# Expert FFN kernel: eager weight chunks beside the row traffic, all six first gathers together, PSUM bits set earlier

## The chip, the cores and the metric

One core of a Trainium2 chip runs the whole program. The metric is the device time of one launch in microseconds (us); each figure shown for the kernel is a median over runs. Five engines work side by side: TensorE (PE in the profile), VectorE (DVE), ScalarE (ACT), GpSimd (POOL) and SyncE (SP). The first three and POOL compute; SP, ACT and POOL also issue DMAs, each on a queue of its own (q1, q10 and q0 in the profile).

## What is computed

```python
# x: (2, 1024, 256); cond_8: (2, 8); 8 experts; D = 256, H = 1024
w_bot = einsum('bg,got->bot', cond_8, cond_weight * mask)       # one 256x256 matrix per batch entry
xf    = einsum('bnt,bot->bno', x, w_bot) + cond_bias            # 2048 rows of 256
top1  = argmax(xf @ gate_w.T + gate_b)                          # one of 8 experts for each row
y     = relu(xf @ w1[e].T + b1[e]) @ w2[e].T + b2[e]            # with e = top1 of the row
out   = x + y
```

## The kernel before

**Prologue.** SP loads the conditioning weights, `xT`, and then the expert weights: 8 experts of 4 chunks of 512 KB (`load_chunk`, L328), two chunks for w1 and two for w2. DVE and POOL build `wbot`; PE turns it, computes the gate's logits and then 16 blocks of 128 conditioned rows (`rows(t)`, L816). ACT moves each block to `xf` (L497). Stores take `xf` to a DRAM tensor `both_rows` (2048 rows of 2 KB; the left half is the conditioned row, the right half the input row for the residual). The stores move 1 KB pieces, in four parts (`STORES`: blocks 0 to 5, 6 to 10, 11 to 13, 14 and 15; semaphores `rows_stored`). ACT also issues one 2 MB copy DRAM to DRAM of the input rows into the right half (L489).

**Routing.** DVE works out from the logits which expert each row goes to, gives each row a slot so that a tile of 128 slots holds rows of one expert, and PE sums the token numbers by slot (L878, 16 small matmuls, which wait for one DVE operation each). DVE writes `tok_of_slot` and signals `routed`; after some 20 small operations more it signals `experts_known` with a plan for each tile.

**Main loop.** 21 tiles of 128 slots are used with these inputs. POOL gathers the rows of a tile from `both_rows` (`gather(i)`, L425, an indirect DMA of 128 rows of 2 KB) into one of six buffers (`RING`), and scatters the result rows (`scatter(i)`, L430). PE transposes a tile (`turn_x`, L897), runs layer 1 (48 matmuls, L909) and layer 2 of the tile before (24 matmuls, L925): its order is `turn_x(i+1)`, `layer1(i)`, `layer2(i-1)`. Values are split into a high and a low half in 16 bits. For x, ACT makes the high half (`x_hi`, L516) and DVE the low one (`x_lo`, L730); for h, ACT `h_hi` (L539) and DVE `h_lo` (L738). ACT seeds the PSUM banks of h with b1 (`seed_h`, L524) and that of y with b2 (`seed_y`, L531), and DVE copies w1 of a tile to a fixed place (`w1_copy`, L712) and writes the result (`y_out`, L743). The weight chunks are split likewise: `high(n)` on ACT (L476, later `high_late`, L505) and `low(n)` on DVE (L622, later `low_late`, L628). Chunks 0 to 6 are split ahead of the loop, 0 to 2 of them on POOL (L415, L417); the loop splits two or so in a tile. Splitting a chunk reads its raw place and writes a place four chunks before it, so `high_late(0)` needs `low(3)` done.

All order within an engine is written out by hand. Before the loop, SP is held at these points:

```python
            for n in range(len(STORES)):
                store_rows(n)            # waits for rows_ready, then the DMA
            for q in range(CPE):
                confirm(q, LOADED // CPE)
            sp.wait_ge(x_in[1], 16)      # gather 1 has landed
```

Chunks 0 to 7 (`LOADED`) are loaded before that, four of them outstanding at any time; chunks 8 to 31 after it, two outstanding. POOL's order is

```python
            for i in range(GATHERED):    # 4
                gather(i)
            pool.wait_ge(experts_known, 1)
            for i in range(SLOT_TILES):
                gather(i + GATHERED)
                scatter(i)
```

and `gather(0)` waits for all four `rows_stored`, for `routed` and for the 2 MB copy. PE, after the token sums, runs 20 matmuls that keep its clock up (`keep_clock_up`, L844), then 6 matmuls over PSUM banks 1 to 6 that set their accumulate bits (L886, `primed`; later seeds are added to by matmuls with start=False). The bank of h is seeded by ACT (`seed_h(0)`) only after that.

Of the kernel before, what the change touches and what calls it, by code (L numbers as in the profile page):

```python
# [36 lines left out]
P = 128  # L37
B, S, D = 2, 1024, 256
E, H, G = 8, 1024, 8
TOK = B * S  # L40
TT = TOK // P
# [4 lines left out]
ST = SLOT_TILES + 1  # L46
# [4 lines left out]
CPE = 2 * CPL  # L51
CHUNKS = E * CPE
AHEAD = 4
POOL_SPLITS = 3
LOADED = 2 * CPE
EARLY = 7
PER_TILE = 2

WSCALE = 64.0
RING = 6  # L60
GATHERED = 4
HALF = KH * P // 2
SURE = TOK // P
LOOPS = (SURE - 2) // RING
# [1 line left out]
STORES = ((0, 6), (6, 11), (11, 14), (14, 16))  # L66
# [8 lines left out]
def build(nc, x_t, x_rows, cond_y, cond_w, cond_mask, cond_bias, gate_t, gate_b, w_all, b1, b2, out):  # L75
    both_rows = nc.dram_tensor("both_rows", [TOK, 2 * D], F32, kind="Internal").ap()
    with ExitStack() as ctx:
# [29 lines left out]
        xf = stage[:, 0:TT * D].rearrange("p (t n) -> p t n", n=D)  # L107
# [29 lines left out]
        b2_all = sb("b2_all", [P, E, D])  # L137
# [12 lines left out]
        ones_h = sb("ones_h", [P, P], BF16)  # L150
# [35 lines left out]
        psum = ctx.enter_context(nc.psum_tensor("psum", [P, 8, 512], F32))  # L186
# [4 lines left out]
        ps_gate_bias = psum[:, 7, 0:1]  # L191
        ps_logits_t = [psum[:, 5 + b, 0:XC] for b in range(B)]
        ps_logits = psum[:, 3, 0:TT * EP]
        ps_count, ps_tok = psum[:, 1, 0:E * TT], psum[:, 2, 0:2 * ST]
        ps_rows = [psum[:, 4 + n, 0:D] for n in range(4)]
        ps_h = [[psum[:, 1 + 2 * n + q, :] for q in range(2)] for n in range(2)]
        ps_y = [psum[:, 5 + n, 0:D] for n in range(2)]
# [89 lines left out]
        def if_used(eng, used, i, work):  # L287

            if not isinstance(i, int) or i < SURE:
                work()  # L290
            elif i < SLOT_TILES:
                with eng.If(used > i):
                    work()
                with eng.Else():
                    eng.nop()
# [18 lines left out]
        @block.sync  # L314
        def _(sp):

            sp.dma_start(y_all[:, :], cond_y.partition_broadcast(P)).then_inc(ld_y, 16)
            for n in range(4):
                sp.dma_start(condw[:, 2 * n:2 * n + 2, :], cond_w[n]).then_inc(ld_cw[n], 16)
                if n == 0:  # L320
                    sp.dma_start(mask, cond_mask).then_inc(ld_mask, 16)

            for b in range(B):
                sp.dma_start(xT[:, :, b * S:(b + 1) * S], x_t[:, :, b * S:(b + 1) * S]).then_inc(ld_x[b], 16)

            def load_chunk(e, q):
                src = w_all[bass.ds(e, 1), :, q * CH:(q + 1) * CH].rearrange("o p n -> (o p) n")
                sp.dma_start(place32(e * CPE + q + AHEAD), src).then_inc(ld_chunk[q], 16)  # L328

            def confirm(q, turn):  # L330

                sp.wait_ge(ld_chunk[q], 16 * turn)
                sp.sem_inc(landed, 1)

            def store_rows(n):

                t, end = STORES[n]
                sp.wait_ge(rows_ready, end)
                sp.dma_start(both_rows[t * P:end * P, 0:D].rearrange("(t p) d -> p t d", p=P),
                             xf[:, t:end, :]).then_inc(rows_stored[n], 16)  # L340

            for q in range(CPE):
                load_chunk(0, q)
            for e in range(1, LOADED // CPE):
                for q in range(CPE):
                    confirm(q, e)
                    load_chunk(e, q)

            for n in range(len(STORES)):
                store_rows(n)  # L350
            for q in range(CPE):
                confirm(q, LOADED // CPE)

            sp.wait_ge(x_in[1], 16)
            sp.wait_ge(wbot0_ready, 1)
            sp.wait_ge(wbot1_ready, 1)
            sp.wait_ge(rows_ps, TT)
            for n in range(len(STORES)):
                sp.wait_ge(rows_stored[n], 16)
            load_chunk(LOADED // CPE, 0)  # L360
            load_chunk(LOADED // CPE, 1)
            sp.dma_start(b2_all[:, :, :], b2.partition_broadcast(P)).then_inc(ld_b2, 16)
            with sp.Fori(LOADED // CPE, E - 1) as e:
                for q in range(CPE):
                    confirm(q, e + 1)
                    load_chunk(e + (q + 2) // CPE, (q + 2) % CPE)
            for q in range(CPE):
                confirm(q, E)
                if q + 2 < CPE:
                    load_chunk(E - 1, q + 2)  # L370

        @block.gpsimd
        def _(pool):
# [48 lines left out]
            def gather(i):  # L422
                if i >= RING:
                    pool.wait_ge(stored[i % RING], 16 * (i // RING))
                g.indirect_dma_start(rows_in[:, i % RING, :], None, both_rows, token(i),  # L425
                                     bounds_check=TOK - 1, oob_is_err=False).then_inc(x_in[i % RING], 16)

            def scatter(i):
                pool.wait_ge(y_ready, i + 1)
                g.indirect_dma_start(out, token(i), res[:, i % RING, :], None,  # L430
                                     bounds_check=TOK - 1, oob_is_err=False).then_inc(stored[i % RING], 16)
# [3 lines left out]
                pool.wait_ge(rows_stored[n], 16)  # L435
            pool.wait_ge(routed, 1)
            pool.wait_ge(x_stored, 16)
            for i in range(GATHERED):
                gather(i)
            pool.wait_ge(experts_known, 1)  # L440
            used = load_used(pool)
            for i in range(SLOT_TILES):
                if_used(pool, used, i + GATHERED, lambda: gather(i + GATHERED))
                if_used(pool, used, i, lambda: scatter(i))
            for i in range(SURE - RING, SLOT_TILES):
                if_used(pool, used, i, lambda: pool.wait_ge(stored[i % RING], 16 * (i // RING + 1)))

        @block.scalar
        def _(act):
# [22 lines left out]
            def high(n):  # L472
                act.wait_ge(landed, n + 1)
                if n >= AHEAD:
                    act.wait_ge(lo_pool, n - AHEAD + 1)
                a.mul(hi_of(n), place32(n + AHEAD), WSCALE).then_inc(hi_ready, 1)  # L476
# [15 lines left out]
            high(1)  # L492


            for t in range(TT):
                act.wait_ge(rows_ps, t + 1)
                a.mul(xf[:, t, :], ps_rows[t % 4], 1.0 / WSCALE).then_inc(rows_ready, 1)  # L497
                if t in HIGH_AFTER:
                    high(B + HIGH_AFTER.index(t))

            def high_late(m):

# [8 lines left out]
            def x_hi(i, b):  # L511
                act.wait_ge(xT_ps, i + 1)
                if late(i, 2):
                    act.wait_ge(h_ps, 2 * i - 2)
                for k in range(KD):
                    last = a.activation(xs[:, b, 0, k * P:(k + 1) * P], ps_xT[b][:, k * P:(k + 1) * P], ACT.Identity,  # L516
                                        bias=bias_col[:, k:k + 1])
                last.then_inc(xhi_ready, 1)

            def seed_h(i, b, e):  # L520

                if late(i, 2):
                    act.wait_ge(hlo_ready, 2 * i - 2)
                a.mul(psum[:, 1 + 2 * b:3 + 2 * b, :].rearrange("p q (c n) -> p (q c) n", n=P),  # L524
                      b1_col[:, bass.ds(e * KH, KH)].unsqueeze(2).to_broadcast([P, KH, P]), WSCALE).then_inc(h_seeded, 1)
# [16 lines left out]
            plan = Plan(act, -1)  # L542
            act.wait_ge(ld_b1, 16)
            act.wait_ge(primed, 1)
            seed_h(0, 0, plan.next_expert)
            x_hi(0, 0)
            split_chunks(act, high_late, 0, plan.goal)
            split_chunks(act, high_late, plan.goal, plan.next_goal)

# [14 lines left out]
        def _(dve):  # L564
# [55 lines left out]
            def low(n):  # L620
                dve.wait_ge(hi_ready, n + 1)
                v.scalar_tensor_tensor(lo_of(n), place32(n + AHEAD), WSCALE, hi_of(n),  # L622
                                       ALU.mult, ALU.subtract).then_inc(lo_late, 1)
# [128 lines left out]
                w1_into(0, 0)  # L752
            with dve.Else():
                dve.nop()
            low(POOL_SPLITS)
            low(POOL_SPLITS + 1)
            x_lo(0, 0)
            for n in range(POOL_SPLITS + 2, EARLY):
                low(n)
            for n in range(FIRST_STORES, len(STORES)):  # L760
                dve.wait_ge(rows_stored[n], 16)
# [22 lines left out]
        def _(pe):  # L784
# [56 lines left out]
            def keep_clock_up(n):  # L841

                for _ in range(n):
                    t_.matmul(psum[:, 6, :], ones_h[:, :], ones_h[:, :].unsqueeze(1).to_broadcast([P, 4, P]),  # L844
                              start=True, stop=True)
# [27 lines left out]
            for t in range(RANKS_AFTER, TT):  # L873
                rows(t)

            for t in range(TT):
                pe.wait_ge(tok_rhs_ready, t + 2)
                last = t_.matmul(ps_tok, oh_slot[:, t, :], tok_rhs[:, t, :], start=(t == 0), stop=(t == TT - 1))  # L878
# [1 line left out]


            pe.wait_ge(routed, 1)
            pe.wait_ge(rows_ready, TT)
            keep_clock_up(20)
            for bank in range(1, 7):
                last = t_.matmul(psum[:, bank, :], ones_h[:, :], ones_h[:, :].unsqueeze(1).to_broadcast([P, 4, P]),  # L886
                                 start=True, stop=True)
            last.then_inc(primed, 1)
            pe.wait_ge(experts_known, 1)


# [89 lines left out]
```

## Time and profile before

| what | value |
|---|---|
| time, median of 3 runs | 191.87 us (191.32 to 192.1) |
| profiled execution | 192.64 us, of which the profile's span is 190.8 us |
| PE busy | 159.0 us (83%) |
| DVE busy | 128.7 us (67%) |
| ACT busy | 107.7 us (56%) |
| POOL busy | 77.5 us (41%) |
| DMA moved | 33.26 MB, mean 174 GB/s |
| mean granted TensorE clock | 0.953 of full |

A granted clock of 1.00 is 2.4 GHz, 0.50 is 1.2 GHz. The prologue ends, and the first layer 1 begins, at 56.85 us; the last matmul ends near 183 us. All times of the rows below are us from the start of the span.

### The profile page before, as it was taken

Reading aid. Unit: us, or ns where it says so; the run is one execution under the profiler, and the core shown is the slowest. Engines: PE = TensorE matmul, PEld = TensorE weight load, DVE = VectorE, ACT = ScalarE, POOL = GpSimd, SP = SyncE. Lnnn points to the kernel's source line nnn. Section 1 sums busy time; section 2 is a strip of 40 time slices with the busy share of each in tenths; the row PEclk is TensorE's granted clock in tenths of the full one; section 3 lists DMA queues with packets and bytes.
Section 4 is the critical chain, followed back from the end, with each engine's and each line's share of the span. In section 5 each row is a group of like instructions: output and inputs, shape, how many; then the busy total and the mean of one; then the engine's idle time right before and its main releaser. Section 6 shows DMA issues by size and latency. Waiting matters only on the chain.

```text
span 190.8 us, 6163 instructions
## 1 busy us (share of the span) xinstructions
PE 159.0 (83%) x1768; PEld 135.5 (71%) x1769; DVE 128.7 (67%) x228; ACT 107.7 (56%) x188; POOL 77.5 (41%) x72
## 2 busy tenths in 40 slices
PE   0084999937959999999998968999999999999730
PEld 0024758824439999898997958999999998888620
DVE  0399488998589889999997983787662442552200
ACT  0710784781048798888989666597664355561100
POOL 2196499920760005554334551464323244222120
PEclk9999999995796999999999996999999999999995
DMA  4999979570389677766886796102222221101000
GB/s 106 361 414 410 405 249 349 192 249 0 110 236 404 234 221 210 249 204 214 290 259 197 220 301 211 35 27 82 82 57 86 61 63 47 38 15 47 3 30 3
DMA packets 13753, 33.26 MB, mean 174 GB/s; under 512 B 2587, under 2 KB 6811, under 8 KB 13600
## 3 DMA queue, kind: packets, MB, share of 16 engines
q1 hardware_dynamic: 8272, 24.39, 36.9%
q0 software_dynamic: 2688, 6.30, 10.8%
q10 hardware_dynamic: 2768, 2.26, 3.8%
q8 instruction: 13, 0.21, 0.5%
q14 instruction: 12, 0.10, 0.2%
HBM read 30.06 MB, written 6.95 MB: 194 GB/s over the span
## 4 chain that ended last, share of the span: by engine, by line
PE 43%; DMA 6%; issue 4%; POOL 2%; DVEq 2%; DVE 2%; ACT 1%; ACTq 1%; POOLq 0%
PE psum L925 21%; PE psum L909 20%; DMA rows_in<-both_rows,tok_of_slot 6%; PE psum L897 2%; POOL out L430 2%; ACT wsp L505 1%; DVE rows_in L743 1%; DVE hT L738 1%; DVEq L270 1%; ACT hT L539 0%; ACTq L505 0%; DVEq L628 0%; DVEq L280 0%; DVE xs L730 0%; ACTq L281 0%
## 5 line engine op out<-in xcount | busy, mean ns | idle before, releaser
L909 PE MATMUL psum<-xs,stage 128*128 128x128 f16 x1008 | 62.6, 224 | 2.3 <-DVE xs L730 2.2
L909 PEld LDWEIGHTS psum<-xs,stage 128*128 128x128 f16 x1008 | 60.6, 101 | 3.6 <-issue 3.2
L925 PE MATMUL psum<-wsp,hT 128*128 x504 | 58.6, 273 | 1.5 <-issue 1.2
L430 POOL DMA_INDIRECT out<-rows_in,tok_of_slot x21 | 23.8, 1133 | 80.3 <-DVE rows_in L743 71.5
L925 PEld LDWEIGHTS psum<-wsp,hT 128*128 128x128 f16 x504 | 47.2, 98 | 8.6 <-issue 2.5
L738 DVE SCALAR_TENSOR_TENSOR hT<-psum,hT 128x512 f16<-128x512 f32 x42 | 27.1, 685 | 13.4 <-ACT hT L539 13.3
L425 POOL DMA_INDIRECT rows_in<-both_rows,tok_of_slot x21 | 27.3, 1300 | 14.8 <-issue 14.8
L628 DVE SCALAR_TENSOR_TENSOR wsp<-wsp x25 | 29.5, 1221 | 3.8 <-ACT wsp L505 3.3
L524 ACT ACTIVATE psum<-b_col 128x1024 f32 x21 | 21.4, 1020 | 18.4 <-PE psum L886 11.0
L505 ACT ACTIVATE wsp<-wsp x25 | 25.2, 1051 | 3.7 <-issue 2.6
L539 ACT ACTIVATE hT<-psum 128x512 f16<-128x512 f32 x42 | 22.6, 585 | 4.9 <-PE psum L909 4.9
L516 ACT ACTIVATE xs<-psum,bias_col 128x128 f16<-128x128 f32 x42 | 13.1, 364 | 19.7 <-PE psum L897 19.2
L730 DVE SCALAR_TENSOR_TENSOR xs<-psum,bias_col,xs 128x128 f16<-128x128 f32 x42 | 12.7, 345 | 13.1 <-ACT xs L516 12.3
L844 PE MATMUL psum<-ones_h 128*128 128x512 bf16 x30 | 10.5, 525 | 11.0 <-DMA wsp<-cond_w 10.2
L712 DVE COPY stage<-wsp 128x4096 f16 (+1 forms) x11 | 13.5, 1223 | 5.1 <-issue 3.6
L844 PEld LDWEIGHTS psum<-ones_h 128*128 128x128 bf16 x30 | 3.6, 124 | 16.3 <-issue 14.2
L743 DVE SCALAR_TENSOR_TENSOR rows_in<-psum,rows_in 128x256 f32<-128x256 f32 x21 | 8.7, 416 | 6.5 <-PE psum L925 6.5
L816 PE MATMUL psum<-stage,wsp 128*128 128x256 f16 x96 | 11.5, 282 | 0.0
L897 PE MATMUL psum<-ident,rows_in 128*128 128x128 f32 x42 | 8.4, 286 | 3.1 <-DMA rows_in<-both_rows,tok_of_slot 3.1
L816 PEld LDWEIGHTS psum<-stage,wsp 128*128 128x128 f16 x96 | 9.8, 102 | 1.5
L583 DVE SCALAR_TENSOR_TENSOR stage<-wsp,y_all,stage 128x512 f32<-128x512 f32 x7 | 7.9, 1134 | 1.8 <-DMA wsp<-cond_w 1.6
L409 POOL TENSOR_TENSOR wsp<-wsp 128x1024 f16<-128x1024 f32 x3 | 7.3, 2458 | 4.4 <-ACT wsp L466 4.4
(109 smaller groups left out, 117.7 us busy)
## 6 DMA issues: line engine op xcount, KB each, us to landing
wsp<-w_all SPq DMA_DIRECT2D x32, 512.0 KB, 5.1
wsp<-cond_w SPq DMA_DIRECT2D x4, 512.0 KB, 7.0
wsp<-x_t SPq DMA_DIRECT2D x2, 1024.0 KB, 11.0
both_rows<-x_rows ACTq DMA_DIRECT2D x1, 2048.0 KB, 8.4
b_all<-b SPq DMA_DIRECT2D x1, 1024.0 KB, 9.0
both_rows<-stage SPq DMA_DIRECT2D x1, 768.0 KB, 3.8
both_rows<-stage SPq DMA_DIRECT2D x1, 640.0 KB, 3.3
both_rows<-stage SPq DMA_DIRECT2D x1, 384.0 KB, 2.9
```

Of the source, the lines that this page charges most:

```text
L425: g.indirect_dma_start(rows_in[:, i % RING, :], None, both_rows, token(i), bounds_check=TOK - 1, oob_is_err=False).then_inc(x_in[i % RING] ...
L430: g.indirect_dma_start(out, token(i), res[:, i % RING, :], None, bounds_check=TOK - 1, oob_is_err=False).then_inc(stored[i % RING], 16)
L505: a.mul(hi_of(m + EARLY), place32(m + EARLY + AHEAD), WSCALE).then_inc(hi_ready, 1)
L524: a.mul(psum[:, 1 + 2 * b:3 + 2 * b, :].rearrange("p q (c n) -> p (q c) n", n=P), b1_col[:, bass.ds(e * KH, KH)].unsqueeze(2).to_broadcast ...
L539: a.activation(hT[:, b, 0, q * HALF:(q + 1) * HALF], ps_h[b][q], ACT.Relu).then_inc(hhi_ready, 1)
L628: v.scalar_tensor_tensor(lo_of(m + EARLY), place32(m + EARLY + AHEAD), WSCALE, hi_of(m + EARLY), ALU.mult, ALU.subtract).then_inc(lo_late, 1)
L712: v.tensor_copy(w1s[:, b, :], wsp[:, bass.ds(expert * (CPE * 2 * CH), CPL * 2 * CH)]).then_inc(w1_ready, 1)
L738: v.scalar_tensor_tensor(hT[:, b, 1, q * HALF:(q + 1) * HALF], ps_h[b][q], 0.0, hT[:, b, 0, q * HALF:(q + 1) * HALF], ALU.max, ALU.subtrac ...
L816: last = t_.matmul(ps_rows[t % 4], x16[:, xp, k, t * P:(t + 1) * P], w_t[:, b, wp, k * D:(k + 1) * D], start=(k + xp + wp == 0), stop=(k = ...
L844: t_.matmul(psum[:, 6, :], ones_h[:, :], ones_h[:, :].unsqueeze(1).to_broadcast([P, 4, P]), start=True, stop=True)
L909: last = t_.matmul(o, w1s[:, b, w:w + P], xs[:, b, xp, k * P:(k + 1) * P], start=False, stop=(c % 4 == 3 and k == KD - 1 and wp == 1), ski ...
L925: last = t_.matmul(ps_y[b], hT[:, b, hp, c * P:(c + 1) * P], w, start=False, stop=(c == KH - 1 and w is low), skip_group_check=True)
```

## The change

- `LOADED` goes from 8 to 20 chunks: SP loads chunks 8 to 19 directly behind 0 to 7, four outstanding, then `b2_all` (a broadcast of 1 MB into SBUF), before its waits. From then on it loads chunks 20 to 31 as before.
- `store_rows` goes from SP's queue to ACT's, each store behind the block that completes it, and so behind the 2 MB copy.
- POOL issues six gathers instead of four before `experts_known`; then `scatter(i)`, and behind it `gather(i + 5)` from i = 1.
- PE's 6 matmuls that set the accumulate bits move ahead of the token sums; 12 matmuls keep the clock up instead of 20. Two PSUM regions (`ps_count`, `ps_tok`) move to banks 0 and 7 for that.
- ACT: `x_hi(0)` goes ahead of `seed_h(0)`. DVE: `x_lo(0)` goes ahead of `low(3)` and `low(4)`.

```diff
-LOADED = 2 * CPE
+LOADED = 5 * CPE
-GATHERED = 4
-        ps_count, ps_tok = psum[:, 1, 0:E * TT], psum[:, 2, 0:2 * ST]
+        ps_count, ps_tok = psum[:, 0, E * TT:2 * E * TT], psum[:, 7, 0:2 * ST]
@@ sync
-            def store_rows(n):
-                t, end = STORES[n]
-                sp.wait_ge(rows_ready, end)
-                sp.dma_start(both_rows[...], xf[:, t:end, :]).then_inc(rows_stored[n], 16)
-            for n in range(len(STORES)):
-                store_rows(n)
+            sp.dma_start(b2_all[:, :, :], b2.partition_broadcast(P)).then_inc(ld_b2, 16)
             for q in range(CPE):
                 confirm(q, LOADED // CPE)
...
-            sp.dma_start(b2_all[:, :, :], b2.partition_broadcast(P)).then_inc(ld_b2, 16)
@@ gpsimd
-            for i in range(GATHERED):
+            for i in range(RING):
                 gather(i)
...
-                if_used(pool, used, i + GATHERED, lambda: gather(i + GATHERED))
                 if_used(pool, used, i, lambda: scatter(i))
+                if i >= 1:
+                    if_used(pool, used, i + RING - 1, lambda: gather(i + RING - 1))
@@ scalar
+            def store_rows(n):
+                t, end = STORES[n]
+                act.wait_ge(rows_ready, end)
+                act.dma_start(both_rows[...], xf[:, t:end, :]).then_inc(rows_stored[n], 16)
...
+                for n, (_, end) in enumerate(STORES):
+                    if t + 1 == end:
+                        store_rows(n)
...
+            x_hi(0, 0)
             seed_h(0, 0, plan.next_expert)
-            x_hi(0, 0)
@@ vector
-            low(POOL_SPLITS)
-            low(POOL_SPLITS + 1)
             x_lo(0, 0)
-            for n in range(POOL_SPLITS + 2, EARLY):
+            for n in range(POOL_SPLITS, EARLY):
                 low(n)
@@ tensor
+            pe.wait_ge(rows_ready, TT)
+            for bank in range(1, 7):
+                last = t_.matmul(psum[:, bank, :], ones_h[...], ..., start=True, stop=True)
+            last.then_inc(primed, 1)
             for t in range(TT):
                 pe.wait_ge(tok_rhs_ready, t + 2)
...
-            pe.wait_ge(rows_ready, TT)
-            keep_clock_up(20)
-            for bank in range(1, 7):
-                last = t_.matmul(psum[:, bank, :], ones_h[...], ..., start=True, stop=True)
-            last.then_inc(primed, 1)
+            keep_clock_up(12)
```

## Rows read from the trace of the kernel before

**Rows 1.** The chain that ended last: start, us, what.
```profile
73.38 4.94 DMA rows_in<-both_rows,tok_of_slot
...
108.28 6.80 DMA rows_in<-both_rows,tok_of_slot
...
115.81 3.95 PE psum L909 x48
...
122.60 2.68 PE psum L909 x48
```

**Rows 2.** Timeline of PE, main loop: start, us, line, operation.
```profile
56.85 4.47 PE L909 MATMUL psum<-xs,stage 128*128 128x128 f16 x48 [2.22 <-DVE xs L730]
61.38 2.84 PE L909 MATMUL psum<-xs,stage 128*128 128x128 f16 x48
64.20 2.79 PE L925 MATMUL psum<-wsp,hT 128*128 x24
...
101.37 0.43 PE L897 MATMUL psum<-ident,rows_in 128*128 128x128 f32 x2 [0.55 <-DMA rows_in<-both_rows,tok_of_slot]
...
115.12 0.69 PE L897 MATMUL psum<-ident,rows_in 128*128 128x128 f32 x2 [2.33 <-DMA rows_in<-both_rows,tok_of_slot]
```

**Rows 3.** Stretches: length, busy us of PE, PEld, DVE, ACT, POOL; clock, DMA share, GB/s.
```profile
107.00:115.10 8.10, 5.79 (x76) 5.16 (x74) 6.73 (x11) 4.83 (x8) 5.23 (x4) 0.99 0.81 252
115.10:122.20 7.10, 7.08 (x74) 6.75 (x75) 4.58 (x7) 4.82 (x8) 2.99 (x2) 0.77 0.41 138
133.40:155.50 22.10, 22.10 (x298) 20.86 (x297) 11.09 (x22) 11.73 (x24) 8.17 (x8) 1.00 0.24 68
```

**Rows 4.** Timeline of POOL: gathers (L425) and scatters (L430).
```profile
47.85 1.24 POOL L425 DMA_INDIRECT rows_in<-both_rows,tok_of_slot  x1 [8.67 <-issue]
...
106.77 1.20 POOL L430 DMA_INDIRECT out<-rows_in,tok_of_slot  x1 [4.27 <-DVE rows_in L743]
108.28 2.03 POOL L425 DMA_INDIRECT rows_in<-both_rows,tok_of_slot  x1 [0.30 <-issue]
```

**Rows 5.** DMA by queue, 14 to 24 us: packets, MB, share of 16 engines.
```profile
q1 hardware_dynamic: 1110, 4.08, 102.8%
```

**Rows 6.** The same, 27 to 34 us (q10) and 34 to 43 us (q1).
```profile
q10 hardware_dynamic: 2038, 2.07, 88.6%
q1 hardware_dynamic: 2111, 2.10, 69.6%
```

**Rows 7.** The same, 4 to 8.5 us, both queues with work.
```profile
q1 hardware_dynamic: 470, 1.47, 84.3%
q10 hardware_dynamic: 546, 0.03, 8.3%
```

**Rows 8.** The same, 57 to 62 us: gathers on q0 beside chunks on q1.
```profile
q1 hardware_dynamic: 298, 1.61, 79.5%
q0 software_dynamic: 149, 0.39, 20.1%
```

**Rows 9.** One gather from issue to landing: issued at 52.01, at 132.01.
```profile
DMA to landing us min/median/max: 7.8/7.8/7.8
DMA to landing us min/median/max: 3.5/3.5/3.5
```

**Rows 10.** Timeline of DVE and ACT around tile 0 and tile 1.
```profile
51.73 1.23 DVE L712 COPY stage<-wsp 128x4096 f16<-128x4096 f16 x1 [2.13 <-issue]
56.14 0.61 DVE L730 SCALAR_TENSOR_TENSOR xs<-psum,bias_col,xs 128x128 f16<-128x128 f32 x2 [0.91 <-ACT xs L516]
56.67 2.35 DVE L622 SCALAR_TENSOR_TENSOR wsp<-wsp 128x1024 f16<-128x1024 f32 x2
60.47 0.60 DVE L730 SCALAR_TENSOR_TENSOR xs<-psum,bias_col,xs 128x128 f16<-128x128 f32 x2
63.26 1.28 DVE L738 SCALAR_TENSOR_TENSOR hT<-psum,hT 128x512 f16<-128x512 f32 x2
...
54.54 1.03 ACT L524 ACTIVATE psum<-b_col 128x1024 f32 x1 [11.01 <-PE psum L886]
```

**Rows 11.** Timeline of PE ahead of tile 0.
```profile
46.82 6.09 PE L844 MATMUL psum<-ones_h 128*128 128x512 bf16 x20 [0.73 <-DVE tok_of_slot L683]
54.04 0.60 PE L897 MATMUL psum<-ident,rows_in 128*128 128x128 f32 x4
```

More of the change, by code:

```diff
@@ L333, in confirm @@
                 sp.sem_inc(landed, 1)
-            def store_rows(n):
-                t, end = STORES[n]
-                sp.wait_ge(rows_ready, end)
-                sp.dma_start(both_rows[t * P:end * P, 0:D].rearrange("(t p) d -> p t d", p=P),
-                             xf[:, t:end, :]).then_inc(rows_stored[n], 16)
             for q in range(CPE):
@@ L492, in _ @@
             high(1)
+            def store_rows(n):
+                t, end = STORES[n]
+                act.wait_ge(rows_ready, end)
+                act.dma_start(both_rows[t * P:end * P, 0:D].rearrange("(t p) d -> p t d", p=P),
+                              xf[:, t:end, :]).then_inc(rows_stored[n], 16)
             for t in range(TT):
@@ L874, in _ @@
                 rows(t)
+            pe.wait_ge(rows_ready, TT)
+            for bank in range(1, 7):
+                last = t_.matmul(psum[:, bank, :], ones_h[:, :], ones_h[:, :].unsqueeze(1).to_broadcast([P, 4, P]),
+                                 start=True, stop=True)
+            last.then_inc(primed, 1)
             for t in range(TT):
@@ L882, in _ @@
             pe.wait_ge(routed, 1)
-            pe.wait_ge(rows_ready, TT)
-            keep_clock_up(20)
-            for bank in range(1, 7):
-                last = t_.matmul(psum[:, bank, :], ones_h[:, :], ones_h[:, :].unsqueeze(1).to_broadcast([P, 4, P]),
-                                 start=True, stop=True)
-            last.then_inc(primed, 1)
+            keep_clock_up(12)
             pe.wait_ge(experts_known, 1)
```

## Prediction

> **What bounds the kernel now.** I read the chain that ended last first, then PE's timeline beside it, then the DMA shares by stretch. From tile 1 on PE is the bound. In the quiet stretch from 133.4 us it is busy all of 22.10 us for four tiles, 5.53 us each [rows 3]. The chain leaves PE in the loop for gathers: at 73.38 us (tile 5), and at 108.28 us, where the gather of tile 11 takes 6.80 us [rows 1]. PE stands idle 0.55 us for tile 9 and 2.33 us for tile 11 [rows 2], and behind the second gap layer 1 takes 3.95 us where it takes 2.68 us later [rows 1], because the mean granted clock of 115.1 to 122.2 us is 0.77, a mixture of the levels 1.2 and 2.4 GHz [rows 3]. Over the two stretches that hold the gap and its slow tile PE spends 8.10 + 7.10 = 15.20 us [rows 3] for two tiles that need 11.06: 4.1 us lost. Tile 9's gap with what surrounds it (0.6) and a wait of 0.4 us for tile 5 bring this to **5.1 us** that the loop can win. Ahead of the loop, the path to the first layer 2 (64.20 us [rows 2]) is routing, keep-up and priming matmuls to 54 us, `seed_h(0)` at 54.54, `x_hi(0)`, `x_lo(0)`, layer 1 of tile 0 at 56.85, slow (4.47 us) after 2.22 us idle [rows 2, 10, 11].
>
> **The loop: what the change gives.** The words "five tiles ahead" change less than they say. Before, `gather(j)` stands behind `scatter(j-5)` in POOL's order; after, for j of 6 and more, it does so too. Tile 11's gather is issued 1.5 us after `scatter(6)` starts [rows 4] in both. Only gathers 4 and 5 move, and gather 5 alone was late: 0.4 us. What cures tiles 9 and 11 is the other edit: chunks 8 to 19 no longer share the engines with them. Issued amid chunk loads, a gather lands in 7.8 us at worst of those that I compare, in a quiet stretch in 3.5 [rows 9]; 108.28 + 3.5 to 4.2 is 111.8 to 112.5, and PE comes free at about 112.6. DVE, though nearly full from 70 to 110 us, is some 2 us ahead of what PE needs. So I take the whole 5.1 us, with 4.5 as the other end (tile 11 just late, as its gather follows DVE's pace, not PE's). With 12 chunks left, two outstanding, the late loads end some 34 us after they start, near 95 us, before tile 11.
>
> **The prologue: what it costs in DMA time.** The engines' work is conserved, so I add it. A chunk is 0.524 MB; q1 alone moves 4.08 MB in 10 us [rows 5], so 12 chunks (6.29 MB) take 15.4 us and `b2_all` 2.6 us. The 2 MB copy took 0.886 x 7 = 6.2 us of engine time and the four stores 0.696 x 9 = 6.3 us [rows 6]. The old chunks 4 to 7 end at about 26.1 us. Then 26.1 + 6.2 + 6.3 + 15.4 + 2.6 = 56.6 us until all is through; if the 1 KB pieces move at the full 0.41 MB/us when mixed with large ones, 11.5 MB takes 28 us: 54.1 us. Before, the engines are free at 43 us and `gather(0)` starts at 47.85 [rows 4]. So 6 to 9 us of backlog stands there at the moment when the gathers want to start; the idle DMA time of the old prologue (some 9 us) covers only half of the added load. b2 and the chunks themselves are waited for by no one early; the stores and the gathers are.
>
> **Who is served last?** The stores now stand on ACT's queue behind the 2 MB copy. While both hardware queues had work at the start, q10 moved 546 pieces and q1 470 [rows 7]: close to one piece of the one for one of the other, whatever their size. Here ACT's pieces are 1 KB and SP's 4 KB, so ACT's queue gets a quarter of the time. From 27.8 us, when the copy's data start, SP has about 85 pieces per engine left and ACT 256: SP is through by about 46 us and b2 by 49, and the rest of the copy and the stores come last. The last store then lands at 54.1 to 56.6 us; I take the middle, **55.4 us**. [...]
>
> **From the last store to layer 2.** Before, `gather(0)` starts 1.1 us after its release (`routed` at 46.75) and lands in 3.5. Now 55.4 + 1.1 + 3.5 = 60.0 us: call the landing G. Turning takes 0.3 to 0.6, `x_hi` 0.6, `x_lo` 0.6: `x_lo(0)` ends at G + 2.0. `seed_h(0)`, 1.03 us [rows 10], now comes behind `x_hi(0)`, so layer 1 starts at G + 2.5; seeded first it would be G + 2.1, a loss of 0.4. Priming ahead of the token sums costs nothing: PE idles from 39.7 to 43.4, 6 matmuls of 0.21 fit. It takes 1.5 us off the old path, but only if rows are there by then; so do the 8 matmuls fewer (12 end at 46.82 + 8 x 0.43 + 4 x 0.21 = 51.1, from 20 in 6.09 [rows 11]). After that PE now idles until G, so layer 1 of tile 0 stays slow as before.
>
> DVE has a cost here. `low(3)` and `low(4)`, 2.35 us, filled its wait for `x_lo(0)`; now all four `low`s stand behind it, in front of `w1_copy(1)` and `x_lo(1)`. Before, 60.47 + 0.60 - 56.75 = 4.3 us lie between the ends of `x_lo(0)` and `x_lo(1)` [rows 10]; now 4.3 + 2.35 = 6.7. Then layer 1 of tile 1 starts at G + 8.8. Two late `low`s (2.35) and the first half of `h_lo(0)` (0.64) [rows 10] put the first layer 2 at G + 11.7; if the idle before tile 1 (1.9 us) drops the clock again, at G + 13.0. Middle G + 12.35 = 72.35 us against 64.20: **8.15 us later**. ACT's issues (0.4 us each, four) lie in its waits for PE between blocks. In sum 8.15 - 5.1 = +3.05 us on the profiled execution's 192.64, which is 0.77 above the median shown: 191.87 + 3.05 = **194.9 us**. Its own range: both ends of the store (54.1, 56.6), of the clock (11.7, 13.0) and of the loop (5.1, 4.5) give +1.1 to +5.5, so 193.0 to 197.4.
>
> **Rivals.**
> 1. The two queues share time equally: ACT's 12.5 us take 25 from 27.8, the last store lands at 53.3, the gather, partly beside chunks, in 4.2: G = 58.6, first layer 2 at 70.95, +6.75 - 5.1 = +1.65: 193.5 us (192.0 to 194.0). For it speaks nothing but the lack of a row with two large loads.
> 2. The rows' queue gets the greater share and the stores land by 47 us (other side). `gather(0)` starts at 47.85 as before, but beside the backlog of chunks: q0 gets 20% of the time there [rows 8], 0.65 us of work take about 3, landing in 5.9: G = 53.75, first layer 2 at 66.1, +1.9 - 5.1 = -3.2: **188.7 us** (187 to 190.9). It decides when the last store lands: the gain is nil at G = 53.75 + 3.2 = 56.95, a last store at 51 to 52 us. For it: the pieces of rows 7 were tiny and their queue may have been limited by its issue, not by the turn. [...]
> 3. Nothing collides, gather lands in 3.5: G = 51.35, first layer 2 at 63.7, -0.5 - 5.1 = -5.6: 186.3 us. Against it the sum of the DMA time.
> 4. The loop's stalls do not go away, as the order of gathers is the same: 4 us lost again on top of the forecast: 199 us.
>
> **Chances.** Forecast 0.38, rival 1 0.15, rival 2 0.30, rival 3 0.09, rival 4 0.04, other 0.04. A change of 0.5% (0.96 us) is about what this measurement can tell: faster (below 190.9) 0.40, same (to 192.8) 0.14, slower 0.46. With signs of both kinds likely, the range for all is 187.0 to 197.4.
>
> **What would show it.** In the profile after: q1 and q10 both with work from 28 us and DMA share near 1 until 54 us or later; their pieces about one to one, and the last part of the copy after SP's chunks; the first gather (L425) on POOL at about 56.5 instead of 47.85; layer 1 of tile 0 at 62.5, at 0.50 clock; four `low`s behind `x_lo(0)`; no wait of PE for tiles 5, 9 and 11 and 5.53 us a tile throughout. The prediction is wrong if the first gather still starts near 48 us: then the stores were not last and rival 2 or 3 holds, by its landing time.

## The result, and the profile after

The changed kernel takes 196.87 us (median of 10 runs, 196.18 to 197.31) where the kernel before takes 191.98 us (median of 10, run beside it): ratio 1.0244, 95% interval 1.0208 to 1.0281. It is slower by 4.9 us; the forecast was 3.05 us slower (194.9 us), and the measured time lies in its range of 193.0 to 197.4 us. The profiled execution took 197.78 us with a span of 196.0 us; that span is 5.2 us longer than the one of before. Some executions of these kernels fall into a slower state, and every ratio with its interval is taken without them, so it can differ a little from the quotient of the medians beside it.

First the page of the changed kernel, part 2, 40 slices of 4.9 us each: DMA share in tenths, then GB/s.

```profile
DMA  4999999999924876576721211211222111100000
GB/s 99 371 411 409 410 374 398 404 398 418 384 85 119 230 234 202 167 233 197 243 83 40 71 48 55 72 34 54 80 85 84 57 55 39 52 2 32 30 25 6
```

The DMA engines are full (nine tenths or more of each slice) from the second slice to the eleventh, about 54 us. That is the backlog of the forecast. Who was served in it is told by the DMA rows by queue (pieces, MB, share of the 16 engines). First 28 to 50 us, both queues with work; then the last 6 us of that.

```profile
q1 hardware_dynamic: 1642, 6.48, 72.5%
q10 hardware_dynamic: 2320, 2.36, 31.0%
...
q1 hardware_dynamic: 427, 2.06, 82.8%
q10 hardware_dynamic: 430, 0.43, 20.2%
```

q10, ACT's queue with the 2 MB copy and the stores, gets 31% of the time with pieces of 1.0 KB on average, q1 with the chunks 72.5% with pieces of 3.9 KB; in the last 6 us they move nearly the same number of pieces. SP is through just after 50 us (16 pieces from 50 to 51 us, 2 behind that), the row stores come last. How they end is told by q10's rows for 54 to 56 us and for 56 to 58 us:

```profile
q10 hardware_dynamic: 372, 0.36, 50.6%
...
q10 hardware_dynamic: 19, 0.02, 2.5%
```

The engines do not end together. All are busy until 54.5 us, then the share falls, and from 56 us to the last piece at 56.7 it is 6 to 7%, about that of one engine in sixteen. Next the ACT queue's issues of the four stores (L490), and POOL's first gather, from the timelines:

```profile
33.53 2.29 ACTq L490 DMA_DIRECT2D both_rows<-stage  x1
38.32 4.11 ACTq L490 DMA_DIRECT2D both_rows<-stage  x1
44.38 5.02 ACTq L490 DMA_DIRECT2D both_rows<-stage  x1
50.14 0.55 ACTq L490 DMA_DIRECT2D both_rows<-stage  x1
...
58.25 1.24 POOL L415 DMA_INDIRECT rows_in<-both_rows,tok_of_slot  x1 [17.33 <-issue]
```

The last store, issued at 50.14, lands 7.0 us later, at 57.1, 0.4 us behind the last data, and the gather starts at 58.25 instead of 47.85 [rows 4]. The second column is new: the issue of a store took 0.36 to 0.40 us in the kernel before and takes up to 5.0 us here, and ACT stands still meanwhile (5.10 us until 49.45). Now PE's timeline, which answers to [rows 2, 11]:

```profile
50.16 2.74 PE L877 MATMUL psum<-ones_h 128*128 128x512 bf16 x6 [5.79 <-ACT stage L495]
52.70 0.74 PE L883 MATMUL psum<-hT,stage 128*128 128x48 bf16 x16
54.17 2.76 PE L843 MATMUL psum<-ones_h 128*128 128x512 bf16 x12 [0.73 <-DVE tok_of_slot L684]
61.83 0.69 PE L897 MATMUL psum<-ident,rows_in 128*128 128x128 f32 x2 [4.90 <-DMA rows_in<-both_rows,tok_of_slot]
...
70.59 2.84 PE L909 MATMUL psum<-xs,stage 128*128 128x128 f16 x48 [1.98 <-DVE xs L731]
73.63 2.79 PE L925 MATMUL psum<-wsp,hT 128*128 x24 [0.19 <-issue]
...
104.43 0.44 PE L897 MATMUL psum<-ident,rows_in 128*128 128x128 f32 x2 [0.36 <-DMA rows_in<-both_rows,tok_of_slot]
...
121.77 0.44 PE L897 MATMUL psum<-ident,rows_in 128*128 128x128 f32 x2 [0.38 <-DMA rows_in<-both_rows,tok_of_slot]
```

The first layer 2 is at 73.63 us, 9.4 us later than before (64.20). In the loop the long waits are gone; two short ones are left. From the turning of tile 3 to that of tile 20 the loop takes 96.16 us (76.26 to 172.42), before 100.37 (66.83 to 167.20): 4.2 us won. +9.4 and -4.2 make the +5.2 us between the two spans.

### The profile page after: what moved, and what is told of

Same layout as the page of the kernel before. It is cut to its first block, busy times and chain, and to the rows that moved or that the text cites. A ratio compares the mean times of both kernels' runs of the same rounds, so it can differ in the third digit from the quotient of the medians.

```text
span 196.0 us, 6101 instructions
## 1 busy us (share of the span) xinstructions
PE 154.6 (79%) x1760; PEld 132.0 (67%) x1761; DVE 128.3 (65%) x228; ACT 107.2 (55%) x188; POOL 84.4 (43%) x72
## 4 chain that ended last, share of the span: by engine, by line
PE 47%; DMA 16%; issue 8%; DVE 8%; ACTq 7%; ACT 5%; DVEq 4%; POOL 2%; SPq 1%; POOLq 0%
PE psum L925 19%; PE psum L909 17%; DMA rows_in<-both_rows,tok_of_slot 6%; ACTq L490 6%; DVE stage L584 4%; DMA both_rows<-stage 4%; DMA wsp<-cond_w 3%; DMA out<-rows_in,tok_of_slot 3%; POOL out L420 2%; PE psum L815 2%; PE psum L897 2%; PE psum L799 2%; PE psum L828 2%; ACT stage L495 2%; DVE wsp L623 1%
## 5 line engine op out<-in xcount | busy, mean ns | idle before, releaser
L909 PE MATMUL psum<-xs,stage 128*128 128x128 f16 x1008 | 60.8, 221 | 2.0 <-DVE xs L731 2.0
L909 PEld LDWEIGHTS psum<-xs,stage 128*128 128x128 f16 x1008 | 58.8, 99 | 3.3 <-DVE stage L713 2.2
L420 POOL DMA_INDIRECT out<-rows_in,tok_of_slot x21 | 26.4, 1259 | 68.6 <-DVE rows_in L744 65.0
L415 POOL DMA_INDIRECT rows_in<-both_rows,tok_of_slot x21 | 31.0, 1476 | 23.4 <-issue 23.4
L843 PE MATMUL psum<-ones_h 128*128 128x512 bf16 x22 | 7.2, 492 | 10.9 <-DMA wsp<-cond_w 10.2
L815 PE MATMUL psum<-stage,wsp 128*128 128x256 f16 x96 | 12.5, 290 | 3.6 <-ACT stage L495 3.5
L897 PE MATMUL psum<-ident,rows_in 128*128 128x128 f32 x42 | 8.8, 294 | 6.9 <-DMA rows_in<-both_rows,tok_of_slot 6.9
L495 ACT ACTIVATE stage<-psum 128x256 f32<-128x256 f32 x16 | 5.6, 385 | 14.9 <-issue 9.3
L843 PEld LDWEIGHTS psum<-ones_h 128*128 128x128 bf16 x22 | 2.4, 116 | 14.1 <-issue 12.1
L897 PEld LDWEIGHTS psum<-ident,rows_in 128*128 128x128 f32 x42 | 5.1, 147 | 8.7 <-DMA rows_in<-both_rows,tok_of_slot 8.3
```

Of the source, the lines that this page charges most:

```text
L815: last = t_.matmul(ps_rows[t % 4], x16[:, xp, k, t * P:(t + 1) * P], w_t[:, b, wp, k * D:(k + 1) * D], start=(k + xp + wp == 0), stop=(k = ...
L897: last = t_.transpose(ps_xT[b][:, k * P:(k + 1) * P], xg[:, r, k * P:(k + 1) * P], ident[:, :])
L909: last = t_.matmul(o, w1s[:, b, w:w + P], xs[:, b, xp, k * P:(k + 1) * P], start=False, stop=(c % 4 == 3 and k == KD - 1 and wp == 1), ski ...
```

## The experiments

Ratios are to the kernel before, run beside it on the same chip, with 95% intervals. "Sum" is the forecast's sum of DMA work in its full form (26.1 us plus copy, stores, chunks and, where it is issued ahead, `b2_all`); the next column is when the last store landed. "Loop" is the time from the turning of tile 3 to that of tile 20.

| run | ratio | sum | last store | first gather starts | first layer 2 | loop |
|---|---|---|---|---|---|---|
| before | 1 | | | 47.85 | 64.20 | 100.4 |
| changed kernel, LOADED 20 | 1.0244 (1.021 to 1.028) | 56.6 | 57.1 | 58.25 | 73.63 | 96.2 |
| LOADED 16 | 1.003 (0.998 to 1.008) | 51.4 | 51.5 | 52.67 | 67.84 | 96.3 |
| LOADED 12 | 0.982 (0.972 to 0.991) | 46.3 | 46.6 | 47.75 | 62.95 | 97.4 |
| LOADED 8 | 0.992 (0.987 to 0.997) | 41.2 | 43.1 | 47.60 | 63.41 | 99.4 |
| kernel before, LOADED 20 alone | 1.030 (1.022 to 1.038) | 54.0 | 54.2 | 55.32 | 73.85 | 95.5 |

With LOADED 8 the rows themselves are ready only at 40 us and the first gather waits for `routed` (46.5 us), so that line does not test the sum.

**LOADED back to 8**, the rest of the change kept.

```diff
-LOADED = 5 * CPE
+LOADED = 2 * CPE
```

> The changed kernel with LOADED back at 8 chunks, all else kept. Backlog theory (12 more chunks fill the DMA engines until 57 us and the stores are served last): the backlog is gone, the four stores issue on ACT in about 0.4 us each, the last lands near 44 us, the first gather starts at 47.9, the first layer 2 near 63.5; but chunks 8 to 19 run beside the loop's gathers again, so PE waits for tiles 9 and 11 and loses about 4 us: 190.8 us, ratio to before 0.99 to 0.998. Rival (the order of the gathers, not the loads, cured the loop): no wait for tiles 9 and 11, about 187 us, ratio 0.975.

Measured: 191.18 us beside 192.47, ratio 0.992. PE's turnings (L897) of tiles 9, 10 and 11 in its timeline:

```profile
101.16 0.43 PE L897 MATMUL psum<-ident,rows_in 128*128 128x128 f32 x2 [1.63 <-DMA rows_in<-both_rows,tok_of_slot]
106.72 0.38 PE L897 MATMUL psum<-ident,rows_in 128*128 128x128 f32 x2
114.81 0.44 PE L897 MATMUL psum<-ident,rows_in 128*128 128x128 f32 x2 [2.37 <-DMA rows_in<-both_rows,tok_of_slot]
```

With the new order of gathers but the old loads both waits are back (1.63 and 2.37 us; before 0.55 and 2.33 [rows 2]); only tile 5's is gone. So the early loads cure the loop, not "five tiles ahead". That its loop is 1.0 us shorter than before's all the same is the clock: from the turning of tile 11 to that of tile 12 it takes 5.60 us at a granted 1.00, where the kernel before took 7.10 at a mean of 0.77 [rows 3] behind a wait as long. The stores issue in 0.37 to 0.39 us each again, and the first layer 2 comes at 63.41: all edits of the prologue but the loads are worth 0.8 us there.

**Only the loads added to the kernel before.** The stores stay on SP's queue, behind the issue of all chunks.

```diff
-LOADED = 2 * CPE
+LOADED = 5 * CPE
```

> The kernel before with LOADED at 20 alone: the stores stay on SP's queue, behind the issue of chunk 19, and ACT issues none. Backlog theory: chunk 19 is issued near 43 us, the stores run last and land near 55, gather 0 lands near 59.5, the first layer 2 at 69 to 70 us, the loop wins 4.4 back: 192.5 to 194, ratio 1.002 to 1.012. Rival (what costs is that ACT is held at the issue of its stores, so that the rows themselves come late): ACT is never held, 187 to 189, ratio under 0.985.

Measured: 199.33 us, ratio 1.030 (1.022 to 1.038), outside both. The last store lands at 54.2 and the first gather starts at 55.32, as the backlog theory has it; the sum without `b2_all` is 54.0 us. ACT is never held, and the gather is 7.5 us late all the same, so the rival falls. The loop, with the old order of gathers, takes 95.5 us: the early loads alone win it. What I missed is the next wait. In that kernel `b2_all` is issued behind the landing of gather 1, now at 62.04, and layer 2 of tile 0 needs it:

```profile
73.85 2.52 PE L925 MATMUL psum<-wsp,hT 128*128 x11 [4.81 <-ACT psum L531]
```

PE idles 4.81 us, and that layer 2 then takes 5.09 us in all instead of 2.79, at a granted 0.50. First layer 2 at 73.85 where I had 69 to 70: the 4.8 us. These two, 7.1 us, are more than the 5.3 to 6.8 by which the time is above what was expected. So moving `b2_all` ahead has a price of its own in the backlog (2.6 us of engine time), and it also keeps this wait away.

**`low(3)` and `low(4)` ahead of `x_lo(0)` again**, in the changed kernel.

```diff
+            low(POOL_SPLITS)
+            low(POOL_SPLITS + 1)
             x_lo(0, 0)
-            for n in range(POOL_SPLITS, EARLY):
+            for n in range(POOL_SPLITS + 2, EARLY):
```

> The changed kernel with low(3) and low(4) back ahead of x_lo(0) on DVE. If the four splits behind x_lo(0) are on the path, as the prediction has it, x_lo(1) ends 2.35 us earlier, layer 1 of tile 1 starts when PE is free, 1.9 us earlier: 194.9 us, ratio to before 1.015, 0.99 of the changed kernel. Rival (DVE is hidden behind PE's slow first tile): no change, 196.8.

Measured: 195.41 us, ratio 1.014 (1.007 to 1.022), where 1.015 was expected. PE's wait before layer 1 of tile 1 (1.98 us in the changed kernel) is gone and the first layer 2 comes at 70.97:

```profile
68.06 0.39 PE L899 MATMUL psum<-ident,rows_in 128*128 128x128 f32 x2
68.29 2.84 PE L911 MATMUL psum<-xs,stage 128*128 128x128 f16 x48
70.97 2.78 PE L927 MATMUL psum<-wsp,hT 128*128 x24
```

Of the 2.66 us between the two kernels' first layer 2, 0.8 us is the first gather, which started earlier in this execution (57.44); the rest is the reorder. The interval of the ratio reaches 1.0222 and just touches that of the changed kernel, so the timeline carries this verdict more than the times do.

**The 2 MB copy on SP's queue**, behind chunk 7; ACT's queue holds the stores alone.

```diff
-            for e in range(1, LOADED // CPE):
+            for q in range(CPE):
+                confirm(q, 1)
+                load_chunk(1, q)
+            sp.dma_start(both_rows[:, D:2 * D]..., x_rows...).then_inc(x_stored, 16)
+            for e in range(2, LOADED // CPE):
                 ...
@@ scalar
-            act.dma_start(both_rows[:, D:2 * D]..., x_rows...).then_inc(x_stored, 16)
```

> The changed kernel with the 2 MB copy of the input rows issued by SP between chunks 7 and 8 instead of by ACT; ACT's queue holds the stores alone, the bytes are the same. Issue theory (ACT was held because its own queue was full of the copy's pieces): the stores issue in 0.4 us each, all 16 blocks of rows are ready at 40.5 us instead of 50.1. Then, if the backlog alone decides: the last store still lands at 55 to 57 us, 195.5 to 197, ratio 1.018 to 1.026. If ACT's hold decides: the last store lands by 48 us, gather 0 by 53, 188 to 190.5, ratio under 0.992.

Measured: 197.13 us, ratio 1.020 (1.013 to 1.028). The issues of the stores on ACT's queue, and POOL's first gather:

```profile
33.54 0.39 ACTq L493 DMA_DIRECT2D both_rows<-stage  x1
36.81 0.38 ACTq L493 DMA_DIRECT2D both_rows<-stage  x1
39.34 0.37 ACTq L493 DMA_DIRECT2D both_rows<-stage  x1
40.45 2.58 ACTq L493 DMA_DIRECT2D both_rows<-stage  x1
...
58.61 1.24 POOL L420 DMA_INDIRECT rows_in<-both_rows,tok_of_slot  x1 [19.49 <-issue]
```

The last store is issued 9.7 us earlier than in the changed kernel (the first at the same time), it lands at 57.5, and the first gather starts 0.4 us later. So what held ACT was what stood in its own queue, the 2 MB copy above all (only the fourth store, behind three others, still takes 2.58 us), but that hold cost nothing: the backlog decides.

**Priming back behind the token sums**, in the changed kernel; the two PSUM regions go back too.

```diff
-            pe.wait_ge(rows_ready, TT)
-            for bank in range(1, 7):
-                ...
             for t in range(TT):
                 pe.wait_ge(tok_rhs_ready, t + 2)
...
+            pe.wait_ge(rows_ready, TT)
             keep_clock_up(12)
+            for bank in range(1, 7):
+                ...
```

> The changed kernel with the six priming matmuls back behind the token sums and the 12 keep-up matmuls (and the two PSUM regions back). Rows are ready at 50 us in the changed kernel, and the token sums there wait for that; here they run at 43.4, routed comes at 46.8 instead of 54.1. If the last store (57 us) is what releases the first gather, nothing moves: 196.4 to 197.4. Rival (the late routing holds the gather or DVE): 1 us or more faster.

Measured: 196.49 us, ratio 1.025 (1.015 to 1.035), as the changed kernel. The late token sums are hidden behind the late stores (the last lands at 56.4, the first gather starts at 57.56). One thing came out otherwise than expected: the token sums ran at 48.80 us, not at 43.4, since in PE's order they stand behind the last `rows(t)`, which wait for the held ACT.

**LOADED at 12 and at 16**, in the changed kernel: the sum's own test.

> The changed kernel with LOADED at 12. By the sum of DMA work the engines are through at 26.1 + 12.5 + 5.1 + 2.6 = 46.3 us, just ahead of the first gather: it starts near 48, the first layer 2 near 63.5, and the loop's loads end 11 us sooner than with 8, before tile 11's gather, so that its wait goes: 187 to 188.5, ratio to before 0.973 to 0.982. Rival (any load beside the rows holds the stores, by the order of service and not by the sum): last store after 48, 190 or more.

> The changed kernel with LOADED at 16. The sum gives 51.4 us, the last store lands near 52, gather 0 near 56.6, the first layer 2 near 68.5, the loop 4.4 us shorter than before: 191.5 to 192.5, ratio 0.997 to 1.003, the crossing point. Rival: the same as at 20, since ACT is held as soon as its ring fills: 195 or more.

Measured: 188.52 us, ratio 0.982 (0.972 to 0.991), and 192.10 us, 1.003 (0.998 to 1.008). The sum of DMA work says 46.3, 51.4 and 56.6 us for 12, 16 and 20 chunks; the last store lands at 46.6, 51.5 and 57.1. The rival of the 16 (as bad as 20) falls: ACT was held there too, once for 5.0 us, and it did not matter; from what filling of its queue on ACT is held, no run shows. So does the rival of the 12 (last store after 48). At 12 tile 11's wait is gone, but tile 9's grew:

```profile
101.42 0.43 PE L897 MATMUL psum<-ident,rows_in 128*128 128x128 f32 x2 [2.29 <-DMA rows_in<-both_rows,tok_of_slot]
```

**Chunks 8 to 11 behind the stores**, on SP, in the kernel before.

```diff
-LOADED = 2 * CPE
+LOADED = 3 * CPE
...
@@ sync: chunks 0 to 7, then the stores, then
+            for e in range(2, LOADED // CPE):
+                for q in range(CPE):
+                    confirm(q, e)
+                    load_chunk(e, q)
```

> The kernel before with chunks 8 to 11 issued by SP right behind the four stores, into DMA time that was idle (43 to 48 us), and all else as before: the first layer 2 stays at 64.2 to 65, the late loads end about 11 us sooner and the wait of tile 11 (4 us with the slow tile behind it) goes: 188 to 188.8, ratio 0.98. If the loop's gain came from anything else than the loads being over by tile 11: no change.

Measured: 191.53 us beside 192.32, ratio 0.985 (0.971 to 0.999). That agrees with the forecast of 0.98, but the interval ends just below 1, so even the gain is barely shown. Its profiled execution took 193.72 us, nearly the slowest of its six (188.35 to 193.75), and I read no line of it; that the wait of tile 11 went is not shown.

**Four late loads outstanding instead of two**: in the kernel before, in the changed one with LOADED 8, and with LOADED 12.

```diff
             load_chunk(LOADED // CPE, 0)
             load_chunk(LOADED // CPE, 1)
+            load_chunk(LOADED // CPE, 2)
+            load_chunk(LOADED // CPE, 3)
...
             with sp.Fori(LOADED // CPE, E - 1) as e:
                 for q in range(CPE):
                     confirm(q, e + 1)
-                    load_chunk(e + (q + 2) // CPE, (q + 2) % CPE)
+                    load_chunk(e + 1, q)
...
-                if q + 2 < CPE:
-                    load_chunk(E - 1, q + 2)
```

> The kernel before with one edit: SP keeps four of the late chunk loads (8 to 31) outstanding instead of two. No gather is issued between 56 and 73 us, so the loads can run at 0.41 MB/us there: 24 chunks take 31 us and are over by 85 to 90 us, before the gathers of tiles 9 and 11. Theory (a late gather beside a load is the loop's only stall, and the number outstanding sets how long the loads last): 5.1 us less, perhaps 1 us lost to slower gathers 3 to 5: 187 to 188.5, ratio 0.972 to 0.98. Rival (more loads outstanding hold each gather longer, tiles 5 to 7 stall instead): 191 or more.

> The changed kernel with LOADED at 8 and four late loads outstanding: the start of that run (first layer 2 at 63.4) with a loop without stalls, 95.5 us from tile 3 to tile 20 instead of 99.4: 187.0 us, ratio 0.972.

> The changed kernel with LOADED at 12 and four late loads outstanding: the wait of tile 9 (2.3 us) goes, first layer 2 at 63: 186.3 us, ratio 0.968. If tile 9's wait came from DVE's pace and not from the loads: 188.5, as with two outstanding.

Measured: 192.07 us, ratio 1.000 (0.995 to 1.005); 189.31 us, 0.982 (0.970 to 0.994); 188.62 us, 0.979 (0.970 to 0.988). My theory was half wrong. In the kernel before the loads do end earlier (the last is issued by 91.7 us, where it was 116.0), but while they last they fill the engines, 0.99 of them from 70 to 90 us, and now tiles 5, 6 and 8 wait, as the rival had it. PE's turnings of these:

```profile
78.51 0.44 PE L897 MATMUL psum<-ident,rows_in 128*128 128x128 f32 x2 [1.01 <-DMA rows_in<-both_rows,tok_of_slot]
85.30 0.44 PE L897 MATMUL psum<-ident,rows_in 128*128 128x128 f32 x2 [1.05 <-DMA rows_in<-both_rows,tok_of_slot]
97.11 0.44 PE L897 MATMUL psum<-ident,rows_in 128*128 128x128 f32 x2 [0.51 <-DMA rows_in<-both_rows,tok_of_slot]
```

The loop takes 99.2 us, against 100.4. In the changed kernel with LOADED 8 it is 97.6 us where I expected 95.5: tiles 7 and 8 wait 0.48 and 0.98 us. With LOADED 12 it is 95.9 us, 1.5 us under that with two outstanding, and tile 9's wait is gone, so it came from the loads and not from DVE's pace; but the profiled execution lost more than this ahead of the loop: layer 1 of tile 1 took 5.28 us, at a granted 0.50. By the ratios, 0.979 and 0.982, two and four outstanding cannot be told apart there.

**Gather ahead of scatter in POOL's loop**, with LOADED 12.

```diff
-                if_used(pool, used, i, lambda: scatter(i))
                 if i >= 1:
                     if_used(pool, used, i + RING - 1, lambda: gather(i + RING - 1))
+                if_used(pool, used, i, lambda: scatter(i))
```

> The changed kernel with LOADED at 12 and, in POOL's loop, gather(i + 5) ahead of scatter(i) instead of behind it: the gather then waits for the landing of scatter(i - 1) only, not for the result of tile i. Theory (what is left in the loop at LOADED 12 is that tile 9's gather is issued at DVE's pace and lands 7 us later beside a load): the gathers are issued about 2 us earlier, tile 9's wait of 2.3 us shrinks to under 0.5: 186.5 to 187.5, ratio 0.970 to 0.975. Rival (POOL, held until a scatter lands, gives the gathers no head start and delays the next scatter): 188.5 or more, ratio 0.98 to 0.985.

Measured: 193.20 us beside 192.55, ratio 1.003 (0.998 to 1.008). The rival holds, and the loss is larger than it had (0.98 to 0.985; with the gather behind the scatter 0.982 was measured). The first two gathers of POOL's loop:

```profile
76.17 1.30 POOL L415 DMA_INDIRECT rows_in<-both_rows,tok_of_slot  x1 [5.16 <-DMA out<-rows_in,tok_of_slot]
...
84.71 1.03 POOL L415 DMA_INDIRECT rows_in<-both_rows,tok_of_slot  x1 [4.93 <-DMA out<-rows_in,tok_of_slot]
```

POOL stands some 5 us at these gathers (2 to 5 at the later ones) until a scatter lands; the scatters behind it come late, the next landing too, and the loop takes 100.3 us, against 97.4, with waits of 1.6, 1.1 and 2.0 us for tiles 7, 8 and 9.

## Why the prediction was right, and where its sizes were off

- **The backlog.** Right. 26.1 us plus the work gave 54.1 to 56.6 us; all engines were busy until 54.5, and q10's last data moved at 56.7. Three values of LOADED (12, 16, 20) and the run with the loads alone follow the same sum.
- **Served last.** Right in kind: the stores came last. While both queues had work they moved one piece for one (682 to 670 from 30 to 38 us), but ACT's queue moved more in the first 2 us (423 to 102) and from 38 to 42 us (595 to 269), so the ratio was 1.4 to 1 over 28 to 50 us and ACT's share 31%, not a quarter. It changes nothing in the sum, because the queue that ends last ends when all work does. Turns of several pieces, as many on both queues, would look as the trace does from 30 to 38 us; no run tells them from single pieces.
- **The landing of the last store.** Mis-sized, and the larger part of the miss. I took the middle of the sum's two ends, 55.4 us; it landed at 57.1. The full sum, in which 1 KB pieces cost what they had cost in the kernel before (2.07 MB in 6.2 us of engine time [rows 6]), came within 0.5 us in every row of the table that tests it, and within 0.9 in the three variants with the same 20 chunks (56.3, 56.4 and 57.5). What the forecast had no term for is the uneven end: by the rate measured from 26.1 to 54.5 us (396 GB/s) the 11.4 MB would have been through at 54.9 with all engines ending together (an estimate), and the last piece moved at 56.7. From there to the landing it was only 0.4 us. (Rival 1 adds 0.5 us to its 27.8 + 25 for this, the forecast's own sum nothing.) With 57.1 G is 61.8, not 60.0.
- **From G to the first layer 2.** G + 11.8 us; forecast 11.7 to 13.0, middle 12.35, so 0.55 us less. Layer 1 of tile 1 started at G + 8.8 as worked out, and behind its 1.98 us of idle it took 2.84 us at a granted 1.00. The two splits moved back in front of `x_lo(0)` were worth 1.9 us, as the run with the order of before shows.
- **The loop.** 4.2 us won, not 5.1 and not quite the lower end of 4.5: tiles 8 and 11 still wait 0.36 and 0.38 us, and their periods are 6.04 and 6.10 us, against the 5.53 us a tile of [rows 3]. Tile 11's gather, with all loads over, landed in 4.4 us: it is late because it is issued late, as the lower end had it. And 1.5 of the 4.1 us that the sum laid to tile 11 is the lower clock (0.77 [rows 3]) of that one execution; the run with LOADED 8 had the same wait without it.
- **ACT's issues.** Wrong: "0.4 us each, in its waits for PE". They took 2.29, 4.11, 5.02 and 0.55 us, the last rows were ready 10 us late, and with priming now ahead of them the token sums and `routed` came 7.4 us late. That it cost nothing is luck, as two runs show: the stores were later still.
- **The order of the gathers.** Right: it removed tile 5's wait (0.22 us in PE's timeline, a period longer by 0.4) and no other.

In numbers: 9.4 - 4.2 = +5.2 us on the profiled execution, against 8.15 - 5.1 = +3.05. The 2.2 us between them are 1.8 for G, -0.55 behind it and 0.9 in the loop.

What stays open: why the granted clock behind 3.06 us of idle was 1.00 in one run and 0.50 in another (below), and how much of LOADED 12's remaining 2.3 us wait could be had without a new one.

## What to carry to other kernels

Before loads are moved "into idle time", add up all DMA work between the last point where the engines are known to be full and the first transfer that someone waits for: bytes over the measured rate (here 0.41 MB/us for the chunks [rows 5], 0.33 for 1 KB pieces [rows 6]), on all queues together. The last store landed within 1 us of that sum in all eight runs in which it was the last thing waited for, and the first gather started 1.2 us behind the landing. The change gains while the sum ends ahead of what else holds the first gather (here `routed` at 46.5 us: 12 chunks, 0.982) and loses about 1 us for each chunk beyond that, by the ratios at 12, 16 and 20. An order of issue on one engine is worth what the last thing in it waits for: the same two splits on DVE cost 1.9 us in front of a late tile, and a gather moved ahead of a scatter took on the scatter's landing as its own wait.

## What the runs showed of the hardware that was not expected

- A DMA issue can hold its engine. With the 2 MB copy (1 KB pieces) waiting in ACT's queue, the issues of further DMAs took 2.29, 4.11 and 5.02 us (up to 6.57 us in the run with late priming); with the copy on SP's queue and the same total load 0.39, 0.38, 0.37 us, and 2.58 us for the fourth.
- Two hardware queues with pieces of 1.0 KB and of 3.7 KB and more on average moved equal numbers of pieces, not of bytes, in two stretches in which both had work: 682 to 670 pieces (0.70 to 2.46 MB) from 30 to 38 us and 430 to 427 pieces (0.43 to 2.06 MB) from 44 to 50 us. In two others the queue with the 1 KB pieces moved more: 423 to 102 from 28 to 30 us, 595 to 269 from 38 to 42 us.
- The 16 engines did not end a backlog together: 2.2 us lay between the end of the full stretch (54.5 us) and the last piece (56.7 us).
- The length of an idle stretch alone did not tell what TensorE's clock would do. With LOADED 8 PE idled 3.06 us before layer 1 of tile 1 and ran it in 2.84 us at a granted 1.00; with LOADED 12 and four loads outstanding it also idled 3.06 us and ran it in 5.28 us, at 0.50:

```profile
60.38 2.84 PE L909 MATMUL psum<-xs,stage 128*128 128x128 f16 x48 [3.06 <-DVE xs L731]
```

```profile
60.13 5.28 PE L909 MATMUL psum<-xs,stage 128*128 128x128 f16 x48 [3.06 <-DVE xs L731]
```

  The first line is PE's timeline with LOADED 8, the second that with LOADED 12 and four outstanding.
- The records give TensorE's clock as a share alone. The 128x512 matmuls of `keep_clock_up` ended 0.43 us apart at a granted 0.50 (3 in 1.46 us and 4 in 1.89 us from 46.82 us on, kernel before) and 0.22 us apart at 1.00 (12 in 2.76 us, one alone 0.38, changed kernel), that is 1.2 and 2.4 columns a nanosecond. This is all that the runs show for the figures in GHz ahead.
